# First layer's score row read from its PSUM bank, fillers behind the turned rows left out, engines' turns laid out anew

## The diff under test

The score row of the first layer stays in bank 1: VectorE's passes read it there (`spread_row`), ScalarE's step `dst0` goes out, and the second turned block of the first layer, which is written to the same bank, waits until all four `logits` passes are done. The count of the semaphore `dst_copied` is one lower everywhere. The fillers behind the turned rows go out: 4 at the second layer's norm and 3 at the third's, for each graph, 14 in all. The turns of VectorE, ScalarE and TensorE are laid out anew; the work of a step is as before. The bias and gate weight copies of ScalarE, which stood behind `dst0`, now stand behind `rows0`.

```diff
--- before.py
+++ after.py
@@ -20,7 +20,7 @@
 LIFT = 1.0 - SLOPE
 MASK = 2.0 ** 56
 WARM_UP = 30
-KEEP_WARM = {"heads": 2, "norm1": 8, "turned1": 4, "norm2": 6, "turned2": 3}
+KEEP_WARM = {"heads": 2, "norm1": 8, "norm2": 6}
 HALF_EACH = 1024.0
 
 
@@ -60,7 +60,7 @@
     + norm(2, ["stats2_3"]) + ["edges", "half2", "rows2", "kinds", "h0", "h1", "w0", "h2", "w1", "h3", "w2", "w3", "x3"] + norm(3, ["stats3"])
     + rounds(("split",), "agg", "joint_r", "joint_n", "joint_z", "mix", "state", "turn"))
 SCALAR_STEPS = (
-    rows(0) + ["dst0", "values0", "u0", "u1", "t0", "u2", "t1", "u3", "t2", "t3"] + rows(1) + ["count", "dst1", "dst2", "dst3", "dst4"]
+    rows(0) + ["values0", "u0", "u1", "t0", "u2", "t1", "u3", "t2", "t3"] + rows(1) + ["count", "dst1", "dst2", "dst3", "dst4"]
     + [s for n in UNITS1 for s in [f"v{n}"] + [f"q{n - 1}"] * (n > 0) + [f"a{n // 4 - 1}"] * (n > 1 and n % 4 == 1)] + ["q15", "a3"]
     + rows(2) + ["z0", "z1", "z2", "z3", "h0", "h1", "h2", "h3"]
     + ["norm3"] * (3 in NORMS_ON_SCALAR) + rounds(("split", "rows3"), "old", "agg", "hidden_n", "joint_r", "joint_z", "mix", "turn"))
@@ -76,19 +76,20 @@
 
 TURNS = {
     "vector": (
-        6, 1, 1, 1, 1, 1, 3, 1, 2, 1, 7, 8, 1, 1, 1, 1, 1, 3, 4, 1, 5, 1, 1, 3, 1, 10, 5, 1, 10, 1,
...
+        8, 1, 1, 1, 1, 1, 3, 1, 7, 6, 1, 1, 1, 1, 1, 1, 1, 5, 1, 1, 2, 1, 6, 2, 1, 11, 2, 1, 14, 1,
...
     ),
     "scalar": (
-        2, 1, 3, 1, 3, 1, 3, 6, 1, 2, 6, 3, 2, 1, 1, 1, 1, 1, 3, 1, 13, 2, 2, 2, 4, 2, 3, 1, 3, 2,
...
+        2, 1, 8, 7, 1, 1, 1, 1, 5, 3, 2, 3, 1, 1, 8, 1, 2, 3, 3, 1, 4, 2, 9, 1, 1, 1, 1, 3, 1, 4,
...
     ),
     "tensor": (
-        3, 1, 1, 2, 1, 1, 7, 6, 1, 2, 5, 4, 1, 1, 1, 1, 10, 1, 3, 1, 1, 1, 2, 1, 1, 2, 1, 2, 2, 2,
...
+        4, 2, 6, 2, 2, 5, 1, 3, 5, 4, 1, 1, 1, 1, 5, 1, 2, 1, 1, 1, 2, 1, 6, 2, 1, 3, 1, 1, 2, 2,
...
         1, 1,
     ),
     "gpsimd": (
@@ -280,6 +281,9 @@
 
         w_banks = graphs[-1].banks
         gates_sb = graphs[-1].pT[:, 1, :, :].rearrange("p h n -> p (h n)")[:, 0:GATES]
+        def spread_row(p, head):
+            return p.spread[:, head - 1, :] if head else p.banks[1][:, :]
+
         def ends_on_tensor(p, r):
 
             return p is graphs[-1] and r == LAYERS - 1
@@ -403,10 +407,7 @@
 
             def spread_of(p, head):
                 act.wait_ge(p.dst_ready, head + 1)
-                if head == 1:
-                    act.wait_ge(p.logits_ready, C)
-                s.activation(p.spread[:, max(head - 1, 0), :], p.banks[head % 2 if head else 1][:, :],
-                             ACT.Copy).then_inc(p.dst_copied, 1)
+                s.activation(p.spread[:, head - 1, :], p.banks[head % 2][:, :], ACT.Copy).then_inc(p.dst_copied, 1)
 
             def exponents(p, unit, head, c):
                 if unit % 4 == 0:
@@ -514,9 +515,8 @@
             s.activation(table_use[:, :], minus_half[:, :], ACT.Exp)
             for graph, step in in_turn("scalar"):
                 step_of(graphs[graph], step)
-                if (graph, step) == (0, "dst0"):
+                if (graph, step) == (0, "rows0"):
                     bias_rows()
-                if (graph, step) == (0, "dst0"):
                     for r in range(LAYERS):
                         gate_weights(r)
                 elif (graph, step) == (0, "t3"):
@@ -623,7 +623,7 @@
 
             def masked_max(p, unit, head, c):
                 mask = p.mask1 if head else p.mask0
-                last = v.tensor_tensor_reduce(out=p.probs[:, unit // 4 % 2, unit % 4, :], in0=p.spread[:, max(head - 1, 0), :],
+                last = v.tensor_tensor_reduce(out=p.probs[:, unit // 4 % 2, unit % 4, :], in0=spread_row(p, head),
                                               in1=mask[:, c, :], scale=1.0 / LIFT, scalar=-3e38,
                                               op0=ALU.subtract, op1=ALU.max, accum_out=p.rmax[:, head, c:c + 1])
                 if unit % 4 == 3:
@@ -633,7 +633,7 @@
                 if unit % 4 == 0:
                     dve.wait_ge(p.max_ready, unit // 4 + 1)
                 row = p.probs[:, unit // 4 % 2, unit % 4, :]
-                v.scalar_tensor_tensor(row, p.spread[:, max(head - 1, 0), :], p.s1_lift[:, head, c:c + 1], row, ALU.min,
+                v.scalar_tensor_tensor(row, spread_row(p, head), p.s1_lift[:, head, c:c + 1], row, ALU.min,
                                        ALU.subtract, reverse1=True).then_inc(p.logits_ready, 1)
 
             def shift_part(p, nth, part):
@@ -665,7 +665,7 @@
                     v.tensor_scalar(p.s1_lift[:, 0, :], p.banks[3][:, 0:C], -LIFT, None, ALU.mult).then_inc(p.s1_copied, 1)
                 elif step[0] == "m" and step[1:].isdigit():
                     if n == 0:
-                        dve.wait_ge(p.dst_copied, 1)
+                        dve.wait_ge(p.dst_ready, 1)
                     dve.wait_ge(p.mask0_ready, n + 1)
                     masked_max(p, n, 0, n)
                 elif step[0] == "u":
@@ -704,7 +704,7 @@
                     unit = int(step[1:])
                     head, c = unit % H1 + 1, unit // H1
                     if c == 0:
-                        dve.wait_ge(p.dst_copied, head + 1)
+                        dve.wait_ge(p.dst_copied, head)
                     if unit == 0:
                         dve.wait_ge(p.mask1_ready, 1)
                         dve.wait_ge(p.count_ready, 1)
@@ -918,8 +918,6 @@
                         pe.wait_ge(p.hn_half, n)
                     last = t.transpose(p.banks[0][:, c * P:(c + 1) * P], p.hn[:, c, :], ident[:])
                 last.then_inc(p.hT_ready, 1)
-                if n in NORMS_ON_SCALAR:
-                    keep_warm(f"turned{n}", p.banks[3])
 
             def spread_of(p, head):
 
@@ -927,15 +925,17 @@
                     pe.wait_ge(p.hT_copied, head + 1)
                     pe.wait_ge(w_step, W_DST - 1 + head)
                 elif head > 2:
-                    pe.wait_ge(p.dst_copied, head - 1)
+                    pe.wait_ge(p.dst_copied, head - 2)
                 t.matmul(p.banks[head % 2 if head else 1][:, :], dst_rep[:, head, :], p.hT[:, :], start=True,
                          stop=True).then_inc(p.dst_ready, 1)
 
             def turn_probs(p, unit):
                 if unit == C:
-                    pe.wait_ge(p.dst_copied, HEADS)
+                    pe.wait_ge(p.dst_copied, H1)
                 elif unit >= 2:
                     pe.wait_ge(p.pT_copied, unit - 1)
+                elif unit == 1:
+                    pe.wait_ge(p.logits_ready, C)
                 pe.wait_ge(p.probs_ready, unit + 1)
                 for j in range(C):
                     last = t.transpose(p.banks[unit % 2][:, j * P:(j + 1) * P],
```

More of the change, by code:

```diff
@@ L78 @@
     "vector": (
[4 rows of a table removed]
[5 rows of a table added]
     ),
     "scalar": (
[3 rows of a table removed]
[3 rows of a table added]
     ),
     "tensor": (
-        3, 1, 1, 2, 1, 1, 7, 6, 1, 2, 5, 4, 1, 1, 1, 1, 10, 1, 3, 1, 1, 1, 2, 1, 1, 2, 1, 2, 2, 2,
-        1, 2, 1, 8, 1, 2, 1, 2, 4, 1, 1, 4, 3, 5, 6, 1, 2, 5, 1, 2, 3, 1, 4, 3, 1, 4, 3, 1, 4, 7,
+        4, 2, 6, 2, 2, 5, 1, 3, 5, 4, 1, 1, 1, 1, 5, 1, 2, 1, 1, 1, 2, 1, 6, 2, 1, 3, 1, 1, 2, 2,
+        1, 2, 1, 5, 1, 4, 1, 1, 4, 1, 1, 4, 3, 5, 6, 1, 2, 4, 1, 3, 5, 1, 2, 5, 1, 2, 5, 1, 2, 7,
         1, 1,
```

## The program it belongs to

```python
def _L0_gnn_ref(h, adj, W, a):
    Wh = jnp.einsum('bnf,of->bno', h, W)
    s1 = Wh @ a1
    s2 = Wh @ a2
    e = jax.nn.leaky_relu(s1[:, :, None] + s2[:, None, :], negative_slope=ALPHA)
    mask = adj == 0
    e = jnp.where(mask, -jnp.inf, e)
    att = jax.nn.softmax(e, axis=-1)
    att = jnp.where(mask, 0.0, att)
    return jnp.einsum('bij,bjo->bio', att, Wh)
...
h = jnp.maximum(_layernorm(x, axis=-1), 0.0)
x = x + _L0_gnn_ref(h, adj, L0_gnn_W, L0_gnn_a)          # one head
h = jnp.maximum(_layernorm(x, axis=-1), 0.0)
x = x + _L1_gnn_ref(h, adj, L1_gnn_W, L1_gnn_b, L1_gnn_a)  # four heads
h = jnp.maximum(_layernorm(x, axis=-1), 0.0)
x = x + _L2_gnn_ref(h, adj, L2_gnn_a0, L2_gnn_a1, L2_gnn_a2, L2_gnn_a3, L2_gnn_bias)
h = jnp.maximum(_layernorm(x, axis=-1), 0.0)
x = x + _L3_gnn_ref(h, adj, L3_gnn_weight, L3_gnn_w_ih, L3_gnn_w_hh, L3_gnn_b_ih, L3_gnn_b_hh)  # three GRU rounds
```

## Where the time went without the edit

| | before |
|---|---|
| time, median of 3 runs | 168.66 us (167.72 to 171.99) |
| the profiled execution | 168.07 us |
| its span on the slowest core, core 4 | 166.1 us |
| busy: TensorE, VectorE, ScalarE, GpSimd | 139.5, 135.3, 109.2, 33.5 us |
| share of the chain that ended last: VectorE, TensorE, ScalarE | 43%, 39%, 5% |
| of it the `masked_max` passes and the `logits` passes | 15% and 13% |
| all fillers and warm-up matmuls of L889 in that chain | 3% |
| mean granted TensorE clock, cores 0 to 7 | 0.969 to 0.990 |

### One profiled run, no edit

One profiled execution on the slowest core, in us unless ns is written; L12 is line 12 of the kernel. 1 busy time (PEld: TensorE's weight loads), 2 busy tenths in 40 slices (PEclk: granted clock), 3 DMA queues, 4 the chain that ended last, 5 costly groups with the idle time before them and its releaser, 6 DMA issues.

```text
span 166.1 us, 2805 instructions; the slowest of 8 cores (164.5 to 166.1 us)
## 1 busy us (share of the span) xinstructions
PE 139.5 (84%) x958; PEld 101.0 (61%) x960; DVE 135.3 (81%) x410; ACT 109.2 (66%) x228; POOL 33.5 (20%) x45
## 2 busy tenths in 40 slices
PE   6968697899989574595976989698699999999992
PEld 2435486777536253484764653558578878888871
DVE  0089999996999999999999849789887685785671
ACT  3003489976577996999999956483349567666630
POOL 2052300098500000000000525500352033031100
PEclk9999999999999999569999999999999999999999
DMA  3899930000000000000000000000000000000004
GB/s 68 223 318 311 312 117 0 0 0 2 4 0 2 0 0 0 4 0 0 4 0 2 6 0 0 0 6 0 0 4 0 0 0 0 0 4 0 0 0 126
DMA packets 4622, 6.28 MB, mean 38 GB/s; under 512 B 256, under 2 KB 2304, under 8 KB 4608
## 3 DMA queue, kind: packets, MB, share of 16 engines
q1 hardware_dynamic: 4464, 5.84, 11.7%
q10 hardware_dynamic: 144, 0.27, 0.6%
HBM read 5.58 MB, written 0.52 MB: 37 GB/s over the span
## 4 chain that ended last, share of the span: by engine, by line
DVE 43%; PE 39%; ACT 5%; DMA 5%; issue 4%; POOL 2%; DVEq 0%
DVE probs L626 15%; DVE probs L636 13%; PE bank L1055 5%; PE bank L1052 5%; PE bank L1053 5%; DMA xin<-in_x 5%; PE bank L953 4%; PE bank L889 3%; PE bank L1079 3%; PE bank L1082 3%; DVE stats L596 2%; PE bank L919 2%; PE bank L1038 2%; POOL rstd L358 1%; PE bank L941 1%
## 5 line engine op out<-in xcount | busy, mean ns | idle before, releaser
L941 PE MATMUL bank<-ident,probs 128*128 128x128 f32 x160 | 25.3, 295 | 10.4 <-ACT probs L416 10.4
L416 ACT ACTIVATE probs<-probs,shift 128x512 f32<-128x512 f32 x40 | 28.7, 719 | 2.2 <-DVE shift L655 2.1
L358 POOL TENSOR_TENSOR rstd<-var_eps,power 128x4 f32<-128x4 f32 x8 | 12.2, 1521 | 89.4 <-DVE var_eps L610 89.3
L636 DVE SCALAR_TENSOR_TENSOR probs<-spread,s_lift,probs 128x512 f32<-128x512 f32 x40 | 29.5, 743 | 0.0
L941 PEld LDWEIGHTS bank<-ident,probs 128*128 128x128 f32 x160 | 19.7, 152 | 15.6 <-issue 10.9
L626 DVE CUSTOM_DVE_ANT_0 probs<-spread,mask 128x512 f32<-128x512 f32 x40 | 26.8, 683 | 0.2 <-ACT spread L408 0.2
L425 ACT ACTIVATE pT<-bank 128x512 f32<-128x512 f32 x40 | 23.1, 592 | 2.1 <-PE bank L941 2.1
L402 ACT ACTIVATE hT<-bank 128x512 f32<-128x512 f32 x8 | 4.8, 597 | 14.0 <-PE bank L919 13.9
L596 DVE BATCH_NORM_STATS2 stats<-xin 128x6 f32<-128x128 f32 x16 | 4.0, 282 | 8.5 <-DMA xin<-in_x 8.4
L889 PE MATMUL bank<-ones_h 128*128 128x512 bf16 x44 | 11.0, 379 | 0.0
L931 PE MATMUL bank<-hT,dst_rep 128*128 128x512 f32 x20 | 10.4, 615 | 0.7 <-ACT hT L402 0.7
(11 more groups left out here) (159 smaller groups left out, 310.1 us busy)
## 6 DMA issues: line engine op xcount, KB each, us to landing
adj_i<-in_adj SPq DMA_DIRECT2D x8, 256.0 KB, 10.0
adjt_i<-in_adj_t SPq DMA_DIRECT2D x2, 1024.0 KB, 13.3
weights_sb<-in_weights SPq DMA_DIRECT2D x1, 579.0 KB, 11.2
xin<-in_x SPq DMA_DIRECT2D x2, 256.0 KB, 9.1
out<-pT SPq DMA_DIRECT2D x2, 256.0 KB, 2.4
weights_sb<-in_weights ACTq DMA_DIRECT2D x1, 261.0 KB, 6.3
```

Of the source, the lines that this page charges most:

```text
L358: g.tensor_tensor(p.rstd[:], p.var_eps[:], power[:], op=ALU.pow).then_inc(p.rstd_ready, 1)
L416: s.activation(row, row, ACT.Exp, bias=p.shift[:, head, c:c + 1], accum_out=p.den[:, head, c:c + 1]).then_inc(p.probs_ready, 1)
L636: v.scalar_tensor_tensor(row, p.spread[:, max(head - 1, 0), :], p.s1_lift[:, head, c:c + 1], row, ALU.min, ALU.subtract, reverse1=True).th ...
L941: last = t.transpose(p.banks[unit % 2][:, j * P:(j + 1) * P], p.probs[:, unit // 4 % 2, unit % 4, j * P:(j + 1) * P], ident[:])
```

## Measured

Change in run time: +1.1%.

| | before | changed |
|---|---|---|
| time, median | 168.12 us (5 runs) | 169.83 us (5 runs) |
| ratio to the kernel before | | 1.0107, 95% interval 1.0072 to 1.0141 |
| median core span | 165.3 us | 166.7 us |
| median of the slowest core's span | 165.8 us | 167.9 us |

The change made the kernel slower by about 1.7 us, clear of the noise and under 2%. In some executions one core, or those of a die, got the lower TensorE clock for longer, and the slowest of these executions are left out of the ratios and of the core spans, which come from 4 executions of the changed kernel and, for the kernel before, from the 23 that ran beside the first four experiments. The profiled execution of the changed kernel took 172.49 us: its slowest core, core 3, ran from 13 to 23 us at the lower clock. So lines are read from core 0 (span 166.4 us), beside core 0 of the kernel before (span 165.7 us).

A forecast was written before the change was run, and what follows sets the result against it. VectorE was taken to bound the kernel from the first attention layer to the second's last scores. Parts of 0.60 + 1.4 - 0.3 = 1.7 us, less 0.7, plus 0.3 for turns, gave 1.3 us off 168.66: 167.4 us, range 164.9 to 170.2.

The forecast's parts named there:

- The new turns only order the same work anew: On all engines, the new order only shifts idle time of TensorE and ScalarE: 0.3 us gained.
- The copy of the first score row: First layer, graph 0: ScalarE's copy of the score row leaves the chain of waits, 0.60 us gained.
- this hold as a way to lose: First layer: score passes that hold bank 1 delay the second turn; named within the slower case, without its own size.
- Reading from PSUM: VectorE's 16 passes over the score row: a bank costs nothing the rows show, yet 0.3 us lost is allowed.
- The 14 fillers: Behind the turned rows: two thirds of 2.16 us in the chain gained, 1.4 us, as transposes need another pass there.
- The 1.0 us that should have been left of the parts: Whole kernel: parts sum to 1.7 us, about 0.7 us swallowed by the full VectorE behind, leaving 1.0 us gained.
- The clock as the way to lose: TensorE's granted clock falls for longer with fewer fillers: about 2.5 us lost, near 170.5 us; slower by over 2%, 0.11.

The follow-up runs named there:

- the first four experiments: Changed kernel with edges pass later in both graphs, 168.48 us; with the old turns, 169.03; with fillers back, 171.71. Kernel before with edges pass earlier, 168.73.

## Looking back

### Why the prediction was wrong

The prediction was 167.4 us, 1.3 us faster, with a range of 164.9 to 170.2 us. The measured 169.83 us lies in the range, but the kernel became slower by 1.07% (0.72 to 1.41%) where a small gain was forecast.

**The main cause.** The new turns let VectorE's `edges` pass of graph 0 start while GpSimd computes the power of the third layer norm of the same graph. The power then takes 2.58 us instead of 1.44 us, and ScalarE's normalizing, TensorE's transposes and all behind them wait for it. With that one pass exchanged with the half of the norm behind it, and nothing else altered, the changed kernel fell from 170.11 to 168.82 us beside a kernel before at 168.13 us: 1.29 of the 1.98 us. By the undisturbed executions alone the loss falls from 0.87% (0.53 to 1.21) to 0.22% (-0.15 to 0.60), which is no longer clear of the noise.

The traces show the same, without the scatter of whole executions. The table has the time from the first turned rows of graph 0's first norm to those of graph 1's third norm, on the core of eight on which it was shortest. The traces are from several chips; the changed kernel had 93.51 us on another one.

| kernel | us |
|---|---|
| before | 92.66 |
| changed | 93.52 |
| changed, graph 0's edges pass exchanged with the half of the norm | 92.76 |
| the same in both graphs | 91.95 |
| changed, fillers put back | 94.30 |
| before, fillers left out | 92.14 |
| before, score row left in its bank | 93.66 |
| before, score row in its bank and fillers left out | 93.17 |

**"The new turns only order the same work anew", 0.3 us gained.** This is the step that failed, and it decided the sign. It counted busy times, which an order leaves alone, and took them as independent of what runs beside them. The power's duration depends on VectorE's pass beside it: it takes 2.29 us in graph 1, in the kernel before too, with the same pass over it, and 1.41 us in the changed kernel once the pass is moved there. The Trainium skill, "SBUF — State Buffer", section "Who interferes with whom", says that VectorE's two-port modes, which a `tensor_scalar` can enter, share a port pair with GpSimd, and that the later of the two stands still until the first is done. The trace agrees on the two engines and on the kind of pass. On who pays it is mixed. In the changed kernel the power began at 91.06 us under a VectorE score pass (90.88 to 91.62 us) that had begun before it, the edges pass (91.55 to 92.77 us) began before that one ended, and the power ended 0.87 us after the edges pass. Without the edges pass there it also ended 0.87 us after the score pass. That fits a power held off by both in turn, as the section has it for the one that comes later; it is read from these times and not tried by itself. With the pass moved in the kernel before, the score pass had ended (91.48 us) when the edges pass began (91.61 us). By the section the power, being there first, should have held up the pass. But the pass kept its 1.21 us, and the power was drawn out from 1.44 to 1.94 us and ended 0.03 us after it.

**The copy of the first score row, 0.60 us gained.** A term of the wrong sign on the turns of before. The copy had set bank 1 free early. With the row kept there, TensorE waited 1.79 us for the last `logits` pass before graph 1's second turned block, the turned rows of graph 0's second norm came 1.0 us later, and the median core went from 165.7 to 166.6 us. The ratio of the times, 1.0058 (0.9988 to 1.0128), doesn't show it by itself, but with the fillers left out too the kernel on the old turns is slower clear of the noise (1.0054, 1.0015 to 1.0093), and the table has the loss as 1.0 us. The prediction named this hold as a way to lose and did not price it. The new turns do mend this: the wait is 0.46 us, and the first score pass of core 0 starts at 14.14 us where it started at 15.1.

**Reading from PSUM, 0.3 us lost.** Nothing was lost: 748 and 682 ns from the bank, 751 and 689 ns from SBUF.

**The 14 fillers, 1.4 us gained, of which 0.7 us swallowed.** The sign was right, and the size roughly. Left out of the kernel before alone, they made the median core 0.9 us shorter, with two undisturbed executions; the table has 0.5 us. Put back into the changed kernel they cost 0.8 us by the table; the time went from 169.83 to 171.71 us on another chip and in 4 runs, with a ratio of 1.0170 (1.0068 to 1.0272) where it had been 1.0107, so that larger size is not shown.

**The 1.0 us that should have been left of the parts.** It isn't there even without the long power: with graph 0's pass exchanged the changed kernel is level with the kernel before, not under it. Part of the reason is the second layer, where the prediction saw no cost in the new order. From the start of graph 1's second-norm power to that of graph 0's third it lasts 49.85 us in the changed kernel, with or without the exchange, and 49.30 us in the kernel before; the fillers left out alone bring it to 49.55 us (on six of eight cores; two were slow by the clock there). Which of the new turns makes the other 0.3 us was not traced.

**The clock as the way to lose.** The stretch from 64 to 87 us did not get slower: its mean granted clock is 0.93 on core 0, and VectorE limits it. But more cores were slow by the clock. Of 96 cores of undisturbed executions of the changed kernel 45% had a mean granted clock of 0.972 or less, and their median span was 167.1 us against 166.1 us for the others; before it was 21% of 320 cores, and 165.6 against 165.2 us. With graph 0's pass exchanged it was still 40% of 48 cores, but with 165.5 against 165.2 us, so the share alone is not what made the loss. One core with a low mean, core 7 of the profiled execution, in three windows (PE, PEld, DVE, ACT, POOL busy, then the granted clock):

```profile
113.80:116.80 3.00, 1.67 (x12) 1.49 (x13) 2.97 (x12) 0.63 (x1) 1.08 (x1) 0.99 0.00 0
116.80:120.20 3.40, 3.40 (x19) 3.40 (x18) 1.65 (x6) 0.63 (x1) 0.32 (x1) 0.50 0.00 0
120.20:124.00 3.80, 3.39 (x16) 2.42 (x15) 3.42 (x12) 1.83 (x3) 2.11 (x2) 1.00 0.00 0
```

TensorE was busy for 1.67 of 3.00 us, then got the 1.2 GHz level for 3.4 us just when 16 matmuls of the third layer stood in the chain; they took 3.38 us where core 0 took 2.05 us. The time is that of the slowest of eight cores, so this can add to it: with graph 0's pass exchanged the median core is 0.1 us over the kernel before, and the median of the slowest core 0.4 us (166.5 against 166.1). Whether any loss is left there is within the noise (0.22%, -0.15 to 0.60), and that the new order makes it in this way is argued from these spans, not shown by a run of its own.

### What to carry to other kernels

A schedule made from durations taken one engine at a time misses pairs that slow each other. When steps are laid out anew, compare the duration of the same instruction before and after: one that grew without new work names its neighbour. In this kernel a short GpSimd step on the chain lost 1.14 us to a long VectorE `tensor_scalar` beside it, and that pass, which had slack, could go one step later at no cost that a run shows. A copy out of PSUM can be worth its time by the bank that it sets free. And a run that gives the forecast time can do so by another path: with the edges pass moved in the kernel before, the time was as forecast, but it was VectorE's order that cost it and not the power, as only the timeline shows.

### What the runs showed of the hardware

The power on 128 x 4 numbers took 1.02 us at its shortest, 1.44 us beside passes over 128 x 512 with two SBUF operands, 1.94 us with the edges pass begun 0.70 us into it, 2.29 us with it begun 1.03 us in, and 2.58 us with it begun 0.49 us in; the pass took 1.21 or 1.22 us each time. Where the pass begins does not settle it alone: in the second norm of graph 0 in the kernel before a like pass (int32 to bf16, 128 x 2048, 1.22 us) began 0.50 us in, and the power took 1.75 us. Two kinds of end stand out. In the cases of 1.44 and 2.58 us, and of 1.91 us at graph 0's second norm of the changed kernel, the power ended 0.86 or 0.87 us after a VectorE pass that ran as it began, or after one that followed that pass without a gap. In the cases of 1.75, 1.94 and 2.29 us it ended 0.03 or 0.04 us after a pass that began 0.50 to 1.03 us in. What decides between the two is open, as the later pass follows another without a gap in the cases of 1.75, 2.29 and 2.58 us alike. Starts and ends of GpSimd instructions are rough in the profile, but these durations recur on all eight cores to 0.01 us. In the first layer the power of graph 1 beside score passes took 1.41 us while they read the row from SBUF and 1.04 us when they read it from PSUM, on the old turns too. In the kernel before, and then in the changed one:

```profile
16.35 0.69 DVE L626 CUSTOM_DVE_ANT_0 probs<-spread,mask 128x512 f32<-128x512 f32 x1
16.54 1.41 POOL L358 TENSOR_TENSOR rstd<-var_eps,power 128x4 f32<-128x4 f32 x1 [3.77 <-DVE var_eps L610]
...
17.14 0.69 DVE L626 CUSTOM_DVE_ANT_0 probs<-bank,mask 128x512 f32<-128x512 f32 x1
17.32 1.04 POOL L362 TENSOR_TENSOR rstd<-var_eps,power 128x4 f32<-128x4 f32 x1 [4.73 <-DVE var_eps L610]
```

So the row in PSUM did help one engine that nobody had in mind: GpSimd. By the same section of the Trainium skill, "SBUF — State Buffer", "Who interferes with whom", a VectorE instruction with two SBUF inputs contends with GpSimd reads, and one with a single SBUF input, outside the two-port modes, does not; the trace agrees, with 1.41 against 1.04 us.
